# Layer 2's low-knot weights two columns at a time, and layer 0's record pass reading three parts side by side with VectorE summing them

## The chip, the cores and the metric

One core of one Trainium2 chip. The metric is the device time of one execution of the program in microseconds. Time before: 21968.16 us, the median of three runs (21961.81 to 21981.75).

## The reference

A graph network of four layers on 12,500 nodes of 32 features and 400,000 edges (sorted by destination), each layer followed by a residual addition and a layernorm. Two of the layers matter here.

Layer 0 is graph attention:

```python
s_src = h @ attn_w[:d]
s_dst = h @ attn_w[d:]
e = s_src[src] + s_dst[dst]
e = jnp.where(e >= 0, e, LEAKY_SLOPE * e)
m = jax.ops.segment_max(e, dst, num_segments=N)
ex = jnp.exp(e - m[dst])
denom = jax.ops.segment_sum(ex, dst, num_segments=N)
out = jax.ops.segment_sum(h[src] * (ex / denom[dst])[:, None], dst, num_segments=N)
```

Layer 2 is a spline convolution. For each edge, two pseudo-coordinates give weights on a 5 x 5 grid of knots (linear in each direction, so at most four are non-zero); each knot has its own 32 x 32 weight matrix. The message of an edge is the sum over knots of weight x (features of the destination node @ matrix of the knot), and messages are summed by source node.

## The kernel before

**Chunks.** After a sort of the edges by pairs of node blocks (98 blocks of 128 nodes), every pass runs over 944 chunks (`CHX`) of 512 edge places: 128 partitions by 4 columns (`TPC`). A pass is a block of five engine programs with semaphores between them. `staggered` (L1992) writes out each engine's order by hand: for every chunk it calls the given stages, each with its lag in chunks, unrolled over a ring of 8 (`DEEP`) or 4 (`RING`) inside a hardware loop. All of an engine's instructions run in that order, so a wait of one holds up those behind it.

**Reading node rows.** Node features that a chunk needs come from one block of 128 nodes. TensorE spreads the chunk's node numbers over the partitions (`spread_rows`, four matmuls of 128 columns, L163), VectorE compares them with the partition's number (`by_node`, L169) and gets a one-hot matrix of 128 nodes by 512 edges in bf16. TensorE then multiplies its 128 x 128 pieces, as weights, with the block's features. Features are fp32, held as three bf16 parts whose sum is the value, in `S_parts[P, NB, 3, SW]` (SW = 33: 32 features and a logit). The block is chosen by a register, which `load_blocks` fills for four chunks at a time.

**The record pass of layer 0** (names with `_sb`, L665 to L754) makes, for every place in source order, the row of its source node, and stores it in `s_src_rows`. For a chunk c:

- ScalarE `copy_idx` (L705) copies the chunk's column of record numbers; GpSimd `fetch` (L695) gathers the edge records with it by an indirect DMA; ScalarE `keep_rel` (L709, four chunks later) takes the node numbers out of them into a table that keeps all chunks; its semaphore `rel_ok` lets `copy_idx` go on to eight chunks further.
- TensorE runs `read` (L735) for chunk c-2 and then `spread_ids` (L163) for chunk c. `read` multiplies each of the four one-hot pieces with the three parts, one after the other, and adds them up in PSUM: twelve matmuls of 33 columns. It waits for the one-hots (`onT_ok`) and for a free one of two PSUM buffers (`rows_ok`).
- VectorE has one stage, `by_nodes` (L169).
- ScalarE `keep_rows` (L714, eight chunks after `copy_idx`) copies the sums from PSUM to SBUF, into a ring of eight slots. It waits for `read_ok` and for the slot's last store (`kept`), and SP's DMA queue stores the slot (L684).

The pass of layer 3 that writes `x3_src` (`emit`, names with `_xs`) reads 3 x 32 columns side by side with one matmul for each column of edges (L1195) and ScalarE keeps all 96 (L1213). The passes named `_pb` and `_fb` collect by source node (`collect_by_feature`), with a gather by GpSimd at L1309.

**The spline pass of layer 2** (L1624 to L1821) is one block as well. Per chunk TensorE has `by_weights` for chunk c-3, `turn_U` for c-1 and `read_nodes` for c. VectorE puts the node's features times the five knot weights of direction 0 into `U` (knots 0 to 3, 128 columns for each of the four edge columns) and `U_last` (knot 4, all four edge columns in one 128 x 128 tile); TensorE turns both round; ScalarE copies them to `U_lo` and `U_hi`. `by_weights` then multiplies, for each edge column j, `U_lo`'s piece with `w_lo` (L1742, 160 columns: five knots of direction 1 by 32 outputs) and adds `U_hi` times `w_hi[:, j]` (L1744). `w_hi` is zero but for the 32 rows of column j, so the one tile `U_hi` serves all four columns. The results stand in `ps_v`, one edge column every 256 floats (`VW`), two to a PSUM bank of 512. A matmul in fp32 shows as two records. VectorE multiplies `ps_v` by the weights of direction 1 (L1798) and adds up to messages.

Of the kernel before, what the change touches and what calls it, by code (L numbers as in the profile page):

```python
# [10 lines left out]
ALU = mybir.AluOpType  # L11
ACT = mybir.ActivationFunctionType
AX = mybir.AxisListType.X

P = 128
N = 12500
E = 400000
D = 32
NB = -(-N // P)
NP = NB * P  # L20
TPC = 4
CE = P * TPC
RING = 4
DEEP = 8
# [9 lines left out]
KS = 5  # L34
# [5 lines left out]
VW = 256  # L40


CHX = -(-((EP + (TPC - 1) * NB * NB + (CE - TPC) * NB) // CE + 1) // 16) * 16
# [8 lines left out]
SW = D + 1  # L52
# [4 lines left out]
def build(nc, t):  # L57

    with ExitStack() as top:
# [26 lines left out]
        def went_on(eng, signal):  # L86

            eng.sem_inc(signal, 1)
# [128 lines left out]
        with ExitStack() as placing:  # L217
# [38 lines left out]
            with ExitStack() as ctx:  # L256
# [26 lines left out]
                ps_r = psum(ctx, "ps_sort_r", 512)  # L283
# [381 lines left out]
        with ExitStack() as ctx:  # L665
            idx = sbuf(ctx, "idx_sb", [P, DEEP, 1], I32)
            rec = sbuf(ctx, "rec_sb", [P, DEEP, TPC, REC])
            onT = sbuf(ctx, "onT_sb2", [P, 2, CE], BF16)
            rows = sbuf(ctx, "rows_sb", [P, DEEP, TPC, SW])
            ps_i = [psum(ctx, f"ps_i_sb{k}", 512) for k in range(2)]  # L670
            ps_r = [psum(ctx, f"ps_r_sb{k}", 512) for k in range(2)]
            rec_in, kept = sems(ctx, "b_rec", DEEP), sems(ctx, "b_kept", DEEP)
            names = ("b_idx", "b_rel", "b_spread", "b_onT", "b_read", "b_rows", "b_tick")
            idx_ok, rel_ok, spread_ok, onT_ok, read_ok, rows_ok, tick = (sem(ctx, n) for n in names)
            dest = s_src_rows.rearrange("(c p) w -> c p w", p=P)
            with nc.Block() as block:
                @block.sync
                def _(sp):
                    for r in range(DEEP):
                        sp.sem_inc(kept[r], 16)  # L680

                    def store(c, u, r):
                        sp.wait_ge(rows_ok, c + 3)
                        sp.dma_start(dest[c], rows[:, r].rearrange("p j w -> p (j w)")).then_inc(kept[r], 16)  # L684

                    staggered(sp, (0, store), chunks=CHX, ring=DEEP)
                    for r in range(DEEP):
                        sp.wait_ge(kept[r], 16 * (CHX // DEEP + 1))

                @block.gpsimd  # L690
                def _(pool):
                    def fetch(c, u, r):
                        pool.wait_ge(idx_ok, c + 1)
                        pool.sem_inc(tick, 1)
                        pool.indirect_dma_start(rec[:, r].rearrange("p j w -> p (j w)"), None, edges_a,  # L695
                                                bass.IndirectOffsetOnAxis(ap=idx[:, r, :], axis=0)
                                                ).then_inc(rec_in[r], 16)

                    staggered(pool, (0, fetch), chunks=CHX, ring=DEEP)

                @block.scalar
                def _(act):
                    def copy_idx(c, u, r):
                        act.wait_ge(rel_ok, c + 1)
                        act.copy(idx[:, r, :], cols(idx_ba, c, 1)).then_inc(idx_ok, 1)  # L705

                    def keep_rel(c, u, r):
                        act.wait_ge(rec_in[r], came(u, 1, DEEP))
                        act.copy(cols(src_rel, c, TPC), rec[:, r, :, R_SRC]).then_inc(rel_ok, 1)  # L709

                    def keep_rows(c, u, r):
                        act.wait_ge(read_ok, c + 3)
                        act.wait_ge(kept[r], came(u, 1, DEEP))
                        act.copy(rows[:, r], ps_r[r % 2][:, 0:TPC * SW].rearrange("p (j w) -> p j w", j=TPC)  # L714
                                 ).then_inc(rows_ok, 1)

                    act.sem_inc(rows_ok, 2)
                    act.sem_inc(rel_ok, DEEP)
                    staggered(act, (0, copy_idx), (4, keep_rel), (8, keep_rows), chunks=CHX, ring=DEEP)

                @block.tensor
                def _(pe):
                    def spread_ids(c, u, r):
                        pe.wait_ge(rel_ok, c + DEEP + 1)
                        pe.wait_ge(onT_ok, c + 1)
                        spread_rows(pe, ps_i[r % 2], src_rel, c).then_inc(spread_ok, 1)

                    def read(c, u, r):
                        load_blocks(pe, blk_b, c, r, 1)
                        pe.wait_ge(onT_ok, c + 3)  # L730
                        pe.wait_ge(rows_ok, c + 1)
                        b = block_of(pe, r, 1)
                        for j in range(TPC):
                            for k in range(3):
                                last = pe.matmul(ps_r[r % 2][:, j * SW:(j + 1) * SW], onT[:, r % 2, j * P:(j + 1) * P],  # L735
                                                 S_parts[:, bass.ds(b, 1), k, :].rearrange("p o f -> p (o f)"),
                                                 start=k == 0, stop=k == 2)
                        last.then_inc(read_ok, 1)

                    staggered(pe, (2, read), (0, spread_ids), chunks=CHX, ring=DEEP)  # L740

                @block.vector
                def _(dve):
                    dve.sem_inc(onT_ok, 2)
                    dve.sem_inc(read_ok, 2)

                    def by_nodes(c, u, r):
                        dve.wait_ge(spread_ok, c + 1)
                        went_on(dve, dve_went_on)
                        dve.wait_ge(read_ok, c + 1)  # L750
                        by_node(onT[:, r % 2, :], ps_i[r % 2][:]).then_inc(onT_ok, 1)

                    staggered(dve, (0, by_nodes), chunks=CHX, ring=DEEP)
        clear_semaphores()  # L754


# [867 lines left out]
        with ExitStack() as ctx:  # L1624
# [32 lines left out]
            with nc.Block() as block:  # L1657
# [74 lines left out]
                def _(pe):  # L1732
# [4 lines left out]
                    def by_weights(c, u, r):  # L1737
                        pe.wait_ge(UT_ok, c + 1)
                        pe.wait_ge(VB_ok, c + 1)
                        for j in range(TPC):  # L1740
                            o = ps_v[r % 2][:, j * VW:j * VW + KS * D]
                            pe.matmul(o, U_lo[:, r % 2, j * P:(j + 1) * P], w_lo[:].rearrange("k a o -> k (a o)"),  # L1742
                                      start=True, stop=False)
                            last = pe.matmul(o, U_hi[:, r % 2, :], w_hi[:, j, :, :].rearrange("k a o -> k (a o)"),  # L1744
                                             start=False, stop=True)
                        last.then_inc(V_ok, 1)

                    def turn_U(c, u, r):
# [233 lines left out]
def came(u, n, ring=RING):  # L1982

    return u * (16 * n // ring) + 16 * n
# [60 lines left out]
```

## Time and profile before

| | |
|---|---|
| median of the runs | 21968.16 us |
| profiled execution, its own time | 21961.12 us |
| its span | 21959.4 us |
| TensorE busy | 18190.3 us (83%) |
| VectorE busy | 14912.7 us (68%) |
| GpSimd busy | 10813.1 us (49%) |
| ScalarE busy | 6064.6 us (28%) |
| TensorE's mean granted clock | 0.794 of full speed |

The passes run one after the other with a barrier between them, so each has its own bound, and the shares above are means over all. A row of the profile names the line of the kernel, the engine, the operation, and the tile that is written and those that are read. PE is TensorE (PEld its weight loads), DVE VectorE, ACT ScalarE, POOL GpSimd, SP SyncE. "Idle before" is the time in which the engine stood still ahead of an instruction, with who released it; "issue" there means that it waited for nothing that the profile shows.

### The profile page before, as it was taken

Reading aid. Unit: us, or ns where it says so; the run is one execution under the profiler, and the core shown is the slowest. Engines: PE = TensorE matmul, PEld = TensorE weight load, DVE = VectorE, ACT = ScalarE, POOL = GpSimd, SP = SyncE. Lnnn points to the kernel's source line nnn. Section 1 sums busy time; section 2 is a strip of 40 time slices with the busy share of each in tenths; the row PEclk is TensorE's granted clock in tenths of the full one; section 3 lists DMA queues with packets and bytes.
Section 4 is the critical chain, followed back from the end, with each engine's and each line's share of the span. In section 5 each row is a group of like instructions: output and inputs, shape, how many; then the busy total and the mean of one; then the engine's idle time right before and its main releaser. Section 6 shows DMA issues by size and latency. Waiting matters only on the chain. (4 is left out here: it accounts for less than half of the span.)

```text
span 21959.4 us, 646255 instructions
## 1 busy us (share of the span) xinstructions
PE 18190.3 (83%) x170338; PEld 15607.1 (71%) x170339; DVE 14912.7 (68%) x35240; ACT 6064.6 (28%) x21497; POOL 10813.1 (49%) x12590
## 2 busy tenths in 40 slices
PE   9887877778888879888899998779999987778433
PEld 9777777766667767767777777667999986555322
DVE  7777777765459978865555555666888876656665
ACT  0111111113335532224433332113444431134211
POOL 0677777776656656610033334762222247700575
PEclk9655555555569999989999999998999999955555
DMA  3000000003356664444477775342333321312223
GB/s 121 20 24 24 24 24 24 24 23 86 89 109 170 170 127 125 124 106 183 183 221 229 229 228 155 102 88 61 84 84 85 84 68 49 48 59 84 73 70 57
DMA packets 2158238, 2163.01 MB, mean 99 GB/s; under 512 B 365594, under 2 KB 1863514, under 8 KB 2150490
## 3 DMA queue, kind: packets, MB, share of 16 engines
q1 hardware_dynamic: 1634906, 1330.94, 19.8%
q0 software_dynamic: 387328, 769.26, 15.6%
q10 hardware_dynamic: 135936, 61.93, 1.0%
q8 instruction: 39, 0.64, 0.0%
q14 instruction: 29, 0.24, 0.0%
HBM read 1330.55 MB, written 830.18 MB: 98 GB/s over the span
## 5 line engine op out<-in xcount | busy, mean ns | idle before, releaser
L498 POOL DMA_INDIRECT edges_a<-rec_s,slot x3136 | 3296.0, 1051 | 1590.6 <-issue 1579.0
L1411 POOL DMA_INDIRECT rows<-flow_src,idx x944 | 905.9, 960 | 3076.6 <-ACT idx L1421 3053.5
L557 PE MATMUL ps_l<-places,onT_s 98*128 98x98 f32 x6272 | 1932.6, 452 | 0.0
L1247 POOL DMA_INDIRECT rows_xd<-x_src,idx_xd x944 | 1015.9, 1076 | 1616.8 <-ACT idx_xd L1257 1405.9
L557 PEld LDWEIGHTS ps_l<-places,onT_s 98*128 98x128 f32 x6272 | 1723.0, 336 | 33.5 <-issue 0.2
L1742 PE MATMUL ps_v<-w_lo,U_lo 128*128 128x160 f32 x7552 | 1721.1, 310 | 0.0
L1744 PE MATMUL ps_v<-w_hi,U_hi 128*128 128x160 f32 x7552 | 1642.5, 299 | 0.0
L1497 DVE TENSOR_TENSOR pre<-ps_h,rows 128x512 f32<-128x512 f32 x944 | 652.8, 691 | 940.5 <-PE ps_h L1462 921.3
L930 POOL DMA_INDIRECT rows_e<-s_src_rows,idx_e x944 | 1010.2, 1070 | 548.3 <-issue 354.7
L836 PE MATMUL ps_s_sa<-ident,rows_sa 128*128 128x128 f32 x7552 | 1097.7, 289 | 198.2 <-DVE s_max L872 126.0
L612 DVE TENSOR_TENSOR picked<-ps_l,on_src_s 128x392 f32<-128x392 f32 x784 | 444.0, 566 | 1191.0 <-PE ps_l L559 1191.0
L1332 PE MATMUL ps_s_pb<-on_pb,rows_pb 128*32 128x128 f32 x7552 | 958.9, 273 | 339.7 <-DMA rows_pb<-spline_msgs,idx_pb 287.6
L1744 PEld LDWEIGHTS ps_v<-w_hi,U_hi 128*128 128x128 f32 x7552 | 1230.9, 190 | 0.0
L1332 PE MATMUL ps_s_fb<-on_fb,rows_fb 128*65 128x128 f32 x7552 | 980.2, 276 | 285.9 <-DMA rows_fb<-flow_back,idx_fb 225.3
L169 DVE TENSOR_SCALAR onT_sb<-ps_i_sb,node_id 128x512 bf16<-128x512 f32 x944 | 708.4, 750 | 743.8 <-PE ps_i_sb L163 734.8
L1270 PE MATMUL ps_s_xd<-rows_xd,on_xd 128*128 128x96 bf16 x3776 | 462.1, 273 | 905.3 <-DMA rows_xd<-x_src,idx_xd 835.6
L1742 PEld LDWEIGHTS ps_v<-w_lo,U_lo 128*128 128x128 f32 x7552 | 1205.0, 190 | 0.0
L799 POOL DMA_INDIRECT rows_sa<-s_src_rows,idx_sa x944 | 890.8, 944 | 627.8 <-ACT idx_sa L813 354.8
L548 PE MATMUL ps_same<-onT_sb 98*128 98x128 bf16 x3136 | 475.0, 306 | 854.5 <-ACT onT_sb L514 854.5
L695 POOL DMA_INDIRECT rec_sb<-edges_a,idx_sb x944 | 890.1, 943 | 580.6 <-issue 306.6
L836 PEld LDWEIGHTS ps_s_sa<-ident,rows_sa 128*128 128x128 f32 x7552 | 920.6, 191 | 357.6 <-DVE s_max L872 253.9
L970 PE MATMUL ps_s_e<-on_e,H_e 128*33 128x128 f32 x7552 | 1025.7, 280 | 158.7 <-DVE sums_T L133 127.1
(284 smaller groups left out, 48712.6 us busy)
## 6 DMA issues: line engine op xcount, KB each, us to landing
flow_src<-rows_fs SPq DMA_DIRECT2D x944, 256.0 KB
onT<-dst_one_hots SPq DMA_DIRECT2D x1888, 128.0 KB
flow_back<-H SPq DMA_DIRECT2D x944, 130.0 KB
dst_one_hots<-onT_sa SPq DMA_DIRECT2D x944, 128.0 KB
onT_e<-dst_one_hots SPq DMA_DIRECT2D x944, 128.0 KB
rec<-edges_a SPq DMA_DIRECT2D x1888, 64.0 KB
x_src<-rows_xs SPq DMA_DIRECT2D x944, 96.0 KB
s_src_rows<-rows_sb SPq DMA_DIRECT2D x944, 66.0 KB
```

The costliest lines, as they stand in the source:

```text
L498: pool.indirect_dma_start(rows_a, bass.IndirectOffsetOnAxis(ap=slot[:, r, j:j + 1], axis=0), rec[:, r, j, :], None).then_inc(scattered[r], 16)
L557: pe.matmul(ps_l[r % 2][:, j * NB:(j + 1) * NB], onT[:, r % RING, j * P:(j + 1) * P], before, start=True, stop=False)
L695: pool.indirect_dma_start(rec[:, r].rearrange("p j w -> p (j w)"), None, edges_a, bass.IndirectOffsetOnAxis(ap=idx[:, r, :], axis=0)).then ...
L799: pool.indirect_dma_start(rows[:, r].rearrange("p j w -> p (j w)"), None, s_src_rows, bass.IndirectOffsetOnAxis(ap=idx[:, r, :], axis=0)). ...
L836: last = pe.matmul(ps_s[r % 2][:, j * P:(j + 1) * P], rows[:, r, j, D:D + 1].to_broadcast([P, P]), ident[:], start=True, stop=True)
L930: pool.indirect_dma_start(rows[:, r].rearrange("p j w -> p (j w)"), None, s_src_rows, bass.IndirectOffsetOnAxis(ap=idx[:, r, :], axis=0)). ...
L970: last = pe.matmul(ps_s[r % 2][0:D + 1, 0:P], H[:, r % RING, j, :], on[:, r, j, :], start=j == 0, stop=j == TPC - 1)
L1247: pool.indirect_dma_start(rows[:, r].rearrange("p j w -> p (j w)"), None, source, bass.IndirectOffsetOnAxis(ap=idx[:, r, :], axis=0)).then ...
L1332: last = pe.matmul(ps_s[r % 2][0:width, 0:P], rows[:, r, j, :], on[:, r, j, :], start=j == 0, stop=j == TPC - 1)
L1411: pool.indirect_dma_start(rows[:, r, :], None, flow_src, bass.IndirectOffsetOnAxis(ap=idx[:, r, :], axis=0)).then_inc(rows_in[r], 16)
L1742: pe.matmul(o, U_lo[:, r % 2, j * P:(j + 1) * P], w_lo[:].rearrange("k a o -> k (a o)"), start=True, stop=False)
L1744: last = pe.matmul(o, U_hi[:, r % 2, :], w_hi[:, j, :, :].rearrange("k a o -> k (a o)"), start=False, stop=True)
```

## The change

In the record pass the three parts are read by one matmul of 99 columns for each edge column, without adding them up in PSUM. VectorE takes over from ScalarE: a new stage `sum_parts` reduces the three parts to one out of PSUM into the ring of slots. It stands in VectorE's order ahead of `by_nodes`, three chunks behind it. ScalarE's `keep_rows` is gone. In layer 2, the `U_hi` matmul is made once for two edge columns (320 columns, written in two pieces of 160 of the same PSUM bank) and first; the two `U_lo` matmuls add to it.

```diff
--- before.py
+++ after.py
@@ -708,15 +708,8 @@
                         act.wait_ge(rec_in[r], came(u, 1, DEEP))
                         act.copy(cols(src_rel, c, TPC), rec[:, r, :, R_SRC]).then_inc(rel_ok, 1)
 
-                    def keep_rows(c, u, r):
-                        act.wait_ge(read_ok, c + 3)
-                        act.wait_ge(kept[r], came(u, 1, DEEP))
-                        act.copy(rows[:, r], ps_r[r % 2][:, 0:TPC * SW].rearrange("p (j w) -> p j w", j=TPC)
-                                 ).then_inc(rows_ok, 1)
-
-                    act.sem_inc(rows_ok, 2)
                     act.sem_inc(rel_ok, DEEP)
-                    staggered(act, (0, copy_idx), (4, keep_rel), (8, keep_rows), chunks=CHX, ring=DEEP)
+                    staggered(act, (0, copy_idx), (4, keep_rel), chunks=CHX, ring=DEEP)
 
                 @block.tensor
                 def _(pe):
@@ -731,10 +724,9 @@
                         pe.wait_ge(rows_ok, c + 1)
                         b = block_of(pe, r, 1)
                         for j in range(TPC):
-                            for k in range(3):
-                                last = pe.matmul(ps_r[r % 2][:, j * SW:(j + 1) * SW], onT[:, r % 2, j * P:(j + 1) * P],
-                                                 S_parts[:, bass.ds(b, 1), k, :].rearrange("p o f -> p (o f)"),
-                                                 start=k == 0, stop=k == 2)
+                            last = pe.matmul(ps_r[r % 2][:, j * 3 * SW:(j + 1) * 3 * SW], onT[:, r % 2, j * P:(j + 1) * P],
+                                             S_parts[:, bass.ds(b, 1), :, :].rearrange("p o k f -> p (o k f)"),
+                                             start=True, stop=True)
                         last.then_inc(read_ok, 1)
 
                     staggered(pe, (2, read), (0, spread_ids), chunks=CHX, ring=DEEP)
@@ -750,7 +742,15 @@
                         dve.wait_ge(read_ok, c + 1)
                         by_node(onT[:, r % 2, :], ps_i[r % 2][:]).then_inc(onT_ok, 1)
 
-                    staggered(dve, (0, by_nodes), chunks=CHX, ring=DEEP)
+                    def sum_parts(c, u, r):
+                        dve.wait_ge(read_ok, c + 3)
+                        went_on(dve, dve_went_on)
+                        dve.wait_ge(kept[r], came(u, 1, DEEP))
+                        dve.tensor_reduce(rows[:, r], ps_r[r % 2][:, 0:TPC * 3 * SW].rearrange(
+                            "p (j k f) -> p j f k", j=TPC, k=3), AX, ALU.add).then_inc(rows_ok, 1)
+
+                    dve.sem_inc(rows_ok, 2)
+                    staggered(dve, (3, sum_parts), (0, by_nodes), chunks=CHX, ring=DEEP)
         clear_semaphores()
 
 
@@ -1737,12 +1737,14 @@
                     def by_weights(c, u, r):
                         pe.wait_ge(UT_ok, c + 1)
                         pe.wait_ge(VB_ok, c + 1)
-                        for j in range(TPC):
-                            o = ps_v[r % 2][:, j * VW:j * VW + KS * D]
-                            pe.matmul(o, U_lo[:, r % 2, j * P:(j + 1) * P], w_lo[:].rearrange("k a o -> k (a o)"),
-                                      start=True, stop=False)
-                            last = pe.matmul(o, U_hi[:, r % 2, :], w_hi[:, j, :, :].rearrange("k a o -> k (a o)"),
-                                             start=False, stop=True)
+                        for h in range(0, TPC, 2):
+                            both = ps_v[r % 2][:, h * VW:(h + 2) * VW].rearrange("p (j v) -> p j v", j=2)[:, :, 0:KS * D]
+                            pe.matmul(both, U_hi[:, r % 2, :], w_hi[:, h:h + 2, :, :].rearrange("k j a o -> k j (a o)"),
+                                      start=True, stop=False, skip_group_check=True)
+                            for j in range(h, h + 2):
+                                last = pe.matmul(ps_v[r % 2][:, j * VW:j * VW + KS * D], U_lo[:, r % 2, j * P:(j + 1) * P],
+                                                 w_lo[:].rearrange("k a o -> k (a o)"),
+                                                 start=False, stop=True, skip_group_check=True)
                         last.then_inc(V_ok, 1)
 
                     def turn_U(c, u, r):
```

## Rows read from the trace of the kernel before

**Rows 1.** Stretches: record pass, layer 3's emit, spline pass; us, busy, clock, DMA.

```profile
core 0: us, PE busy (x) PEld busy (x) DVE busy (x) ACT busy (x) POOL busy (x), PEclk, DMA share, GB/s
...
4955.00:6410.00 1455.00, 1208.09 (x15104) 926.13 (x15104) 708.56 (x945) 482.33 (x2832) 890.07 (x944) 0.50 0.40 86
...
19380.00:20490.00 1110.00, 916.56 (x7552) 637.98 (x7552) 708.39 (x944) 452.22 (x944) 0.00 (x0) 0.50 0.25 84
...
14996.00:17932.00 2936.00, 2933.24 (x31124) 2922.30 (x31123) 2394.93 (x5661) 1177.16 (x3772) 868.02 (x2820) 1.00 0.30 84
```

**Rows 2.** By tile: count, ns min/median/max, first and last start.

```profile
L163 PE MATMUL ps_i_sb<-identb,src_rel x3776: 268/286/314, 4959.5 to 6406.2; 128*128 128x128 bf16 x199
...
L163 PE MATMUL ps_i_xs<-identb,src_rel x3776: 283/314/314, 19380.6 to 20485.9; 128*128 128x128 bf16 x199
...
L1309 POOL DMA_INDIRECT rows_pb<-spline_msgs,idx_pb x944: 940/945/13424, 17936.3 to 19216.8; - x189
```

**Rows 3.** The record pass by line: busy us, mean ns, idle before and releasers.

```profile
L695 POOL DMA_INDIRECT rec_sb<-edges_a,idx_sb x944 | 890.1, 943 | 580.6 <-issue 306.6 <-ACT idx_sb L705 274.0
...
L735 PE MATMUL ps_r_sb<-S_parts,onT_sb 128*128 x11328 | 679.1, 195 | 240.0 <-issue 165.4 <-ACT rows_sb L714 35.6 <-DVE onT_sb L169 9.0
...
L714 ACT COPY rows_sb<-ps_r_sb 128x132 f32<-128x132 f32 x944 | 253.6, 269 | 849.3 <-PE ps_r_sb L735 797.9 <-issue 51.2
```

**Rows 4.** Timeline of the record pass, weight loads of three steps: start us, us.

```profile
5518.85 0.61 PEld L735 LDWEIGHTS ps_r_sb<-S_parts,onT_sb 128*128 128x128 bf16 x12 [0.26 <-issue]
...
5519.45 0.51 PEld L163 LDWEIGHTS ps_i_sb<-identb,src_rel 128*128 x4
...
5520.19 0.61 PEld L735 LDWEIGHTS ps_r_sb<-S_parts,onT_sb 128*128 128x128 bf16 x12 [0.23 <-issue]
```

**Rows 5.** Timeline of layer 3's emit pass.

```profile
20001.32 0.29 PEld L1195 LDWEIGHTS ps_x_xs<-X_parts,onT_xs 128*128 128x128 bf16 x4 [0.69 <-issue]
...
20001.54 0.44 PEld L163 LDWEIGHTS ps_i_xs<-identb,src_rel 128*128 x4
...
20001.62 0.63 PE L163 MATMUL ps_i_xs<-identb,src_rel 128*128 128x128 bf16 x4
...
20002.19 0.29 PEld L1195 LDWEIGHTS ps_x_xs<-X_parts,onT_xs 128*128 128x128 bf16 x4 [0.21 <-issue]
...
20002.40 0.75 DVE L169 TENSOR_SCALAR onT_xs<-ps_i_xs,node_id 128x512 bf16<-128x512 f32 x1 [0.59 <-PE ps_i_xs L163]
```

**Rows 6.** VectorE's instructions by form: busy, mean ns.

```profile
L618 DVE TENSOR_REDUCE place_of<-picked 128x4 f32<-128x392 f32 x784 | 430.1, 549 | 0.1
...
L593 DVE TENSOR_REDUCE shifts_s<-ps_u 128x4 f32<-128x12 f32 x490 | 77.3, 158 | 0.0
...
L1033 DVE TENSOR_TENSOR tmp<-X 128x3136 f32<-128x3136 f32 x4 | 13.7, 3425 | 0.1
...
L1027 DVE TENSOR_REDUCE small<-X 128x98 f32<-128x3136 f32 x4 | 13.7, 3420 | 0.1
```

**Rows 7.** Timeline of VectorE in the pass after the record pass.

```profile
7302.31 0.74 DVE L169 TENSOR_SCALAR onT_sa<-ps_i_sa,node_id 128x512 bf16<-128x512 f32 x1
...
7302.97 0.15 DVE L872 TENSOR_TENSOR s_max<-s_max,top_s 128x1 f32 x1
```

**Rows 8.** Timeline of GpSimd in layer 2's collecting pass.

```profile
18607.19 0.94 POOL L1309 DMA_INDIRECT rows_pb<-spline_msgs,idx_pb  x1 [0.30 <-issue]
```

**Rows 9.** DMA issues: KB each, us to landing.

```profile
spline_msgs<-msg ACTq DMA_DIRECT2D x944, 64.0 KB, 1.6
```

**Rows 10.** Timeline of TensorE, spline pass and layer 1; the group of L1456.

```profile
16001.05 0.43 PE L1742 MATMUL ps_v<-w_lo,U_lo 128*128 128x160 f32 x2
...
16001.32 0.43 PE L1744 MATMUL ps_v<-w_hi,U_hi 128*128 128x160 f32 x2
...
12502.34 1.02 PE L1456 MATMUL ps_h<-w_c,recT 128*128 128x512 f32 x2
...
L1456 PE MATMUL ps_h<-w_c,recT 128*128 128x512 f32 x1888 | 969.3, 595 | 0.8 <-ACT recT L1426 0.7
```

## The prediction

> **What bounds the kernel now.** I cut the execution into passes and read one row of stretches for each pass of interest [rows 1]. The spline pass of layer 2 has TensorE busy for 2933 of 2936 us at a granted clock of 1.00: TensorE is its bound and nothing else matters there. The record pass of layer 0 (1455 us) is less plain: TensorE 83% busy at a clock of 0.50 (its 1.2 GHz level), GpSimd 61%, VectorE 49%, ScalarE 33%. First matmul to last [rows 2] it takes (6406.2 - 4959.5) / 943 = 1.534 us for a chunk, of 944.
>
> Who waits for whom in it [rows 3]: ScalarE's copy of the rows waits 797.9 us for TensorE; TensorE hardly ever waits for either (35.6 and 9.0 us). Its own idle time is mostly put down to its issue, that is to its sequencer: 165.4 us, 0.175 us for a chunk. So the record pass is TensorE's too, counting its instruction supply. Within a chunk [rows 4] the twelve row matmuls' weight loads take 0.61 us before those of the spreading start (5518.85 to 5519.45), and chunk follows chunk in 1.34 us (to 5520.19) when no sequencer gap falls in it. 1.34 + 0.175 is 1.52: that accounts for the pass.
>
> **Part 1, the record pass: what is removed from TensorE.** Twelve matmuls of 33 columns become four of 99: the same 396 columns, eight weight loads and eight matmuls fewer, and one address to work out instead of three. I needn't model that, since the last pass of the same form already runs it: in layer 3's emit pass four matmuls of 96 columns read the parts side by side, also at clock 0.50 [rows 1]. There the first spreading load follows the first reading load by 0.22 us (20001.32 to 20001.54), and a chunk can follow in 0.87 us (to 20002.19) [rows 5]. So a gap-free chunk costs TensorE 1.34 - (0.61 - 0.22) = 0.95 us, with gaps 1.12 us. That pass as a whole takes (20485.9 - 19380.6) / 943 = 1.172 us [rows 2]. Per chunk TensorE stops being the bound if anything else needs over 1.12.
>
> **What VectorE gains.** One sum of 396 elements to 132, out of PSUM. The nearest rows [rows 6]: a reduction of 392 from SBUF takes 549 ns, one of 12 from PSUM, in groups of three, 158 ns. The slope between them is 391 / 380 = 1.03 ns for an element, so 158 + 384 x 1.03 = 554 ns; I take 0.56. That the groups are short should cost nothing: 98 groups take as long as an elementwise operation on the same 3136 elements (3420 against 3425 ns), and the 12 elements in threes show no excess either. Back to back VectorE pays less than these durations: a comparison of 0.74 us is followed after 0.66 us [rows 7]. So VectorE needs about 0.66 + 0.48 = 1.14 us for a chunk.
>
> **What ScalarE loses, and GpSimd gets.** The copy of the rows (269 ns) leaves ScalarE; with it goes the wait for TensorE that stood ahead of the next index copy. GpSimd waited 274.0 us for that index [rows 3]. Without it ScalarE depends only on its own gathers, and GpSimd can issue at its own pace: 0.94 us and a gap of 0.30, so 1.24 to 1.25 us for a chunk, as in the layer 2 collecting pass [rows 8]. Its gather takes the same 943 ns in the record pass [rows 3]. It is a floor that the change does not touch.
>
> **The added waits.** On VectorE the sum of chunk c-3 stands ahead of the comparison of chunk c. Its wait for the read is long satisfied; its wait for the slot (stored eight chunks, 10 us, before) is covered, since a store of 64 KB lands in 1.6 us [rows 9]. The new wait that matters is TensorE's: read(c) needs sum(c-2), for the two PSUM buffers, and the sum now queues behind a comparison. That closes a loop over two chunks: reading load to the comparison of the chunk spread with it, 1.08 us (20001.32 to 20002.40, [rows 5]); 0.66 until the sum behind it starts; 0.56 for the sum; about 0.15 to hand over (an estimate: in the same rows the spreading ends at 20001.62 + 0.63 = 20002.25 and VectorE starts at 20002.40). 2.45 us for two, 1.22 for one. SP's queue gets the same stores by another hand, and the DMA engines are 0.40 busy [rows 1]: nothing there.
>
> **The sum for part 1.** Four clocks for a chunk: TensorE 1.12, VectorE 1.14, the loop 1.22, GpSimd 1.25. They lie close, and every pass shown runs somewhat above its largest one, because sequencer gaps and branches do not all fall into slack. I take 1.31, a choice: 0.06 above GpSimd's floor. The collecting pass, whose floor is the same 1.25, measures (19216.8 - 17936.3) / 943 = 1.358 [rows 2]; that is my upper value, 1.25 the lower. Gain: (1.534 - 1.31) x 944 = 211 us; between 166 and 268. I keep TensorE's clock at 0.50, since the emit pass, with the same shape of work, is granted that too [rows 1].
>
> **Part 2, layer 2's weights.** The columns that TensorE streams stay the same: four times 160 become two times 320. Two records of 160 columns take 0.27 us (16001.05 to 16001.32), 135 ns each; one of 512 columns takes 1.02 - 0.59 = 0.43 us [rows 10]. The columns alone, two cycles each at 2.4 GHz, are 133.3 and 426.7 ns, so a record costs some 2 to 3 ns beside them, and the weight loads, of one size in both, are not on the path, or the pitch would not go with the columns. Sixteen records become twelve: at most 4 x 2 x 944 = 8 us less, at least nothing. I take 5. Nothing waits differently: both orders need the same semaphore first, and VectorE (2395 us of 2936) has room [rows 1].
>
> **Sum.** The profiled execution took 21961.1 us (span 21959.4). 21961 - 211 - 5 = 21745. The median of the runs shown, 21968.2, lies 7 us above that execution, so I forecast 21750 us. A measurement of this kernel can tell about 0.2% (44 us) from no change.
>
> **Rivals.**
>
> *GpSimd paces the pass with interruptions.* The collecting pass's gathers have the same median as here, 945 ns, but one of them took 13.4 us [rows 2]; if VectorE's added work brings such stretches to the record pass, the chunk costs 1.36 to 1.42: gain 166 to 108 us, time 21800 to 21855. Against it: with VectorE reading PSUM, as here before and after, the 944 gathers average 943 ns [rows 3].
>
> *Strided reading.* The sum's innermost step is 33 floats in PSUM; no row of before has that. If each element cost two turns, the sum takes 0.15 + 2 x 396 x 1.03 = 0.96 us, VectorE 0.66 + 0.88 = 1.54 us: no gain in part 1, time 21965. What speaks for this is the Trainium skill: "SBUF — State Buffer", in its section on the DMA port swizzle, says that PSUM is held in lines of two floats and that non-contiguous patterns slow matmuls markedly. By it the sum could well cost this double; no row here tests a step this wide, only that groups of three cost nothing when contiguous.
>
> *Slower: VectorE becomes the bound.* One mechanism: the sum costs more than 0.96 us, because of the step and of closing 132 groups, in place of a 0.27 us copy on an engine that had room. From there each further 0.1 us costs 94 us. At 1.2 us a chunk costs 0.66 + 1.12 = 1.78 us and the time is 21963 + 0.246 x 944 = 22195. For it: the sum puts a PSUM-reading instruction of unshown pattern on the path that TensorE waits for. Against: the rate of all its rows near 1.04 ns an element.
>
> *The part of layer 2 does nothing*: 5 us, inside the noise either way.
>
> **Chances.** 0.62 for the forecast (21690 to 21790), 0.20 for GpSimd interrupted, 0.08 for strided at no gain, 0.06 for slower, 0.04 for a gain beyond 21690 (a floor lower than shown, or a higher clock). The range leaves out that last case, the slower one and most of the strided: 21685 to 21860. Faster by over 0.2%: 0.62 + 0.20 + 0.04 + a little of the strided, 0.87. Same 0.07. Slower 0.06.
>
> **What would show it.** Right: the record pass ends about 210 us earlier; TensorE's idle time there names VectorE's sum; the new reduction averages near 560 ns; GpSimd's gathers come 1.25 to 1.3 us apart and its waits for the index are gone; layer 2's pass stays within 10 us of 2936 at full clock. Wrong: a reduction above 0.9 us, gathers above 1 us on average, or a record pass with TensorE still never waiting.

## The result and the profile after

21730.1 us, the median of four runs (21718.99 to 21747.27), against 21965.0 us for the kernel before, measured beside it (21941.91 to 21981.75): a ratio of 0.9894, 95% interval 0.9877 to 0.9912. The forecast was 21750, in a range from 21685 to 21860. The profiled execution took 21747.3 us (span 21745.6), 213.9 us less than the one of before.

First the stretches of the record pass and of the spline pass, in the columns of [rows 1]:

```profile
4937.00:6203.00 1266.00, 946.74 (x7552) 675.61 (x7552) 1125.61 (x1889) 346.88 (x1888) 890.73 (x944) 0.50 0.50 99
14780.00:17708.00 2928.00, 2924.91 (x27362) 2614.49 (x27360) 2396.81 (x5662) 1169.20 (x3772) 868.77 (x2822) 1.00 0.30 84
```

In the record pass TensorE goes from 15104 instructions to 7552 and from 1208 us busy to 947. VectorE goes from 709 to 1126 us, 89% of the stretch: now the busiest engine. The clock is 0.50 as before. The spline pass still has TensorE busy without a gap.

The tiles, in the form of [rows 2] (ns min/median/max, then the first and the last start, which give the length of a pass):

```profile
L163 PE MATMUL ps_i_sb<-identb,src_rel x3776: 283/287/314, 4941.3 to 6199.1; 128*128 128x128 bf16 x199
...
L749 DVE TENSOR_REDUCE rows_sb<-ps_r_sb x944: 556/560/571, 4945.2 to 6201.7; 128x132 f32<-128x396 f32 x189
...
L695 POOL DMA_INDIRECT rec_sb<-edges_a,idx_sb x944: 938/944/984, 4938.4 to 6170.7; - x189
...
L1745 PE MATMUL ps_v<-w_lo,U_lo x7552: 299/299/474, 14784.5 to 17705.6; 128*128 128x160 f32 x199
```

The record pass takes 6199.1 - 4941.3 = 1257.8 us (1446.7 before), 1.334 us for a chunk: 189 us less. The spline pass takes 2921.1 us (2931.2 in the execution of before, by the same matmuls, 14998.5 to 17929.6): 10 us less. The sum of both is 199 us; the other 15 us are wandering of passes that the change does not touch. The sort alone, from its first scatter to its last, takes 4232.5 us in place of 4250.5, and over the profiles below anywhere between 4219 and 4254. That is why the experiments are read from the lengths of the two changed passes, which repeat within a few us (the record pass of before takes 1446.7 and 1451.2, that of the change 1257.8, 1259.4 and 1257.8), and not from the totals.

The record pass by line, in the form of [rows 3]:

```profile
L695 POOL DMA_INDIRECT rec_sb<-edges_a,idx_sb x944 | 890.7, 944 | 373.6 <-issue 212.0 <-ACT idx_sb L705 161.6
L169 DVE TENSOR_SCALAR onT_sb<-ps_i_sb,node_id 128x512 bf16<-128x512 f32 x944 | 705.8, 748 | 138.9 <-PE ps_i_sb L163 134.9 <-issue 3.5
...
L727 PE MATMUL ps_r_sb<-S_parts,onT_sb 128*128 x3776 | 483.6, 280 | 310.9 <-DVE rows_sb L749 269.4 <-issue 6.5
```

TensorE, which hardly waited for anybody before, now waits 269.4 us for VectorE's sum (588 times), and VectorE in turn 134.9 us for TensorE's spreading. Two engines that wait for each other, neither of them full: that is how a loop looks. GpSimd waits 161.6 us for its index, where it was 274.0: less, but not gone. Of these waits 46.7 us fall into the 85 us from 6080 to 6165, at the end of the pass; `lag2_deep` below takes that up.

The loop itself, in the timeline of the pass (start us, us, engine, line; rows of other engines left out):

```profile
5500.37 0.75 DVE L169 TENSOR_SCALAR onT_sb<-ps_i_sb,node_id 128x512 bf16<-128x512 f32 x1 [0.31 <-PE ps_i_sb L163]
...
5501.04 0.56 DVE L749 TENSOR_REDUCE rows_sb<-ps_r_sb 128x132 f32<-128x396 f32 x1
...
5501.85 0.30 PEld L727 LDWEIGHTS ps_r_sb<-S_parts,onT_sb 128*128 128x128 bf16 x4 [0.71 <-issue]
5501.86 0.51 PE L727 MATMUL ps_r_sb<-S_parts,onT_sb 128*128 x4 [0.53 <-DVE rows_sb L749]
...
5502.20 0.48 PEld L163 LDWEIGHTS ps_i_sb<-identb,src_rel 128*128 x4
...
5503.02 0.75 DVE L169 TENSOR_SCALAR onT_sb<-ps_i_sb,node_id 128x512 bf16<-128x512 f32 x1 [0.29 <-PE ps_i_sb L163]
```

From the comparison at 5500.37 to the sum is 0.67 us; the sum takes 0.56; 0.25 us after its end (5501.60) TensorE loads for the reading (5501.85); 1.17 us later the next comparison starts (5503.02) that waited for TensorE. 2.65 us for two chunks, 1.325 for one, against 1.334 measured over the pass.

### The profile page after: what moved, and what is told of

It is laid out like the page before. It is cut to its first block and busy times, and to the rows that moved or that the text cites. A ratio compares the mean times of both kernels' runs of the same rounds, so it can differ in the third digit from the quotient of the medians.

```text
span 21745.6 us, 621945 instructions
## 1 busy us (share of the span) xinstructions
PE 17919.2 (82%) x159010; PEld 15057.6 (69%) x159011; DVE 15323.0 (70%) x36184; ACT 5913.7 (27%) x20553; POOL 10815.1 (50%) x12590
## 5 line engine op out<-in xcount | busy, mean ns | idle before, releaser
L1742 PE MATMUL ps_v<-w_hi,U_hi 128*128 128x320 f32 x3776 | 1403.8, 453 | 0.0
L1745 PE MATMUL ps_v<-w_lo,U_lo 128*128 128x160 f32 x7552 | 1334.4, 299 | 0.0
L169 DVE TENSOR_SCALAR onT_fs<-ps_i_fs,node_id 128x512 bf16<-128x512 f32 x944 | 708.7, 751 | 645.2 <-PE ps_i_fs L163 645.2
L1309 POOL DMA_INDIRECT rows_pb<-spline_msgs,idx_pb x944 | 986.6, 1045 | 327.4 <-issue 215.3
L1332 PEld LDWEIGHTS ps_s_pb<-on_pb,rows_pb 128*32 128x32 f32 x7552 | 764.2, 110 | 542.7 <-issue 214.2
```

The source lines that it names most:

```text
L1309: pool.indirect_dma_start(rows[:, r].rearrange("p j w -> p (j w)"), None, source, bass.IndirectOffsetOnAxis(ap=idx[:, r, :], axis=0)).then ...
L1332: last = pe.matmul(ps_s[r % 2][0:width, 0:P], rows[:, r, j, :], on[:, r, j, :], start=j == 0, stop=j == TPC - 1)
L1742: pe.matmul(both, U_hi[:, r % 2, :], w_hi[:, h:h + 2, :, :].rearrange("k j a o -> k j (a o)"), start=True, stop=False, skip_group_check=True)
L1745: last = pe.matmul(ps_v[r % 2][:, j * VW:j * VW + KS * D], U_lo[:, r % 2, j * P:(j + 1) * P], w_lo[:].rearrange("k a o -> k (a o)"), start ...
```

## The experiments

Two theories could explain 1.33 us for a chunk. By **L**, the loop: TensorE's reading waits for a PSUM buffer which VectorE frees late, since the sum of chunk c-3 stands behind a comparison. By **D**, VectorE's own work: it is 89% busy, and the pass cannot go faster than it does. Where no ratio is given, the numbers are those of one execution. All pass lengths below are from the first to the last start of the spreading matmuls (record pass) or of the `U_lo` matmuls (spline pass), as above.

### rec_alone: the record pass of the change with the spline pass of before

```diff
-                        for h in range(0, TPC, 2):
...
+                        for j in range(TPC):
+                            o = ps_v[r % 2][:, j * VW:j * VW + KS * D]
+                            pe.matmul(o, U_lo[:, r % 2, j * P:(j + 1) * P], w_lo[:].rearrange("k a o -> k (a o)"),
+                                      start=True, stop=False)
+                            last = pe.matmul(o, U_hi[:, r % 2, :], w_hi[:, j, :, :].rearrange("k a o -> k (a o)"),
+                                             start=False, stop=True)
```

> The record pass changed as in the change, layer 2's matmuls as before. Pass lengths are from the first to the last start of the spreading (L163) in the record pass, and of the U matmuls in the spline pass. Theory: nearly the whole gain sits in the record pass: 1258 us as with the whole change (1447 before), spline pass 2931 us as before; total about 190 us under before (ratio 0.991). Rival: the two parts help each other, or part of the gain came from elsewhere (the sort pass was 18 us shorter in the profile of after): then the record pass is not 1258 or the total gains clearly less than 190.

Measured: 21772.1 us against 21994.7, a ratio of 0.9900 (0.9884 to 0.9917). The record pass took 1259.4 us, the spline pass 2931.6. Within what a total can tell, all of the gain comes from the record pass; the two parts do not touch each other. One line of this profile matters beyond that, the stretch of its record pass:

```profile
4932.00:6196.00 1264.00, 947.07 (x7552) 676.29 (x7552) 1124.80 (x1887) 346.40 (x1883) 890.50 (x944) 1.00 0.54 99
```

The granted clock is 1.00 here and 0.50 in the profile of the change, for the same instructions, and the pass is equally long. The pace of the matmuls tells which of the two levels it really had. Four spreading matmuls of 128 columns in this record pass, and in the pass after it, which has 1.00 in both profiles:

```profile
5500.64 0.66 PE L163 MATMUL ps_i_sb<-identb,src_rel 128*128 128x128 bf16 x4
...
7000.92 0.39 PE L163 MATMUL ps_i_sa<-identb,dst_rel 128*128 128x128 bf16 x4
```

In the profile of the change the same two take 0.66 and 0.39 us as well. So TensorE paces through this record pass as at the slower level in both executions, and the 1.00 is most likely a matter of the profile's record: this profile has no clock event before 6209 us and shows 1.00 for all of the sort as well, where that of the change falls to 0.50 at 675 us.

### spline_alone: the spline pass of the change with the record pass of before

The edit is the last hunk of the diff alone, the one in layer 2.

> Only layer 2's matmuls changed, record pass as before (1447 us). Theory, each record costs about 2.3 ns over its columns and four of sixteen are saved: spline pass 2931 to 2921 us. Rival, the columns alone count: 2931 us. Total within noise of before either way.

Measured: record pass 1451.2 us, spline pass 2921.3 us (2931.2 before): 10 us. The total of that execution, 22012.3 us against 21994.7, shows nothing of it; 10 us are 0.05%.

### lag2: the sum two chunks behind the comparison, not three

```diff
-                    staggered(dve, (3, sum_parts), (0, by_nodes), chunks=CHX, ring=DEEP)
+                    staggered(dve, (2, sum_parts), (0, by_nodes), chunks=CHX, ring=DEEP)
```

> The change, but VectorE sums chunk c-2 instead of c-3 ahead of comparing chunk c, so that the read of chunk c no longer waits for a sum that stands behind the comparison of c. Theory L (the record pass at 1.334 us a chunk is held by the loop over two chunks sum, read, spreading, comparison, sum, 2.65 us): the loop is cut, GpSimd's 1.25 us becomes the bound, and since GpSimd issued its gathers over 1232 us the pass takes about 1240 us instead of 1258. Theory D (VectorE's own work and its instruction supply hold the pass): unchanged, 1258 us. Theory G (GpSimd and the gathers already hold it): unchanged too, with GpSimd never ahead.

Measured: a record pass of 1236.9 us, 21 us less, and 21744.9 us against 21994.7, 0.9888 (0.9871 to 0.9904).

```profile
L163 PE MATMUL ps_i_sb<-identb,src_rel x3776: 283/287/314, 4932.0 to 6168.9; 128*128 128x128 bf16 x199
```

VectorE does exactly the same work, only in another order. That is for L and against D. The total can't tell it from the change's own 0.9894; the length of the pass does.

### four_psum: four PSUM buffers for the rows, order unchanged

```diff
-            ps_r = [psum(ctx, f"ps_r_sb{k}", 512) for k in range(2)]
+            ps_r = [psum(ctx, f"ps_r_sb{k}", 512) for k in range(4)]
...
-                        sp.wait_ge(rows_ok, c + 3)
+                        sp.wait_ge(rows_ok, c + 5)
...
-                    dve.sem_inc(rows_ok, 2)
+                    dve.sem_inc(rows_ok, 4)
```

(and `ps_r[r % 4]` in the reading and the sum)

> The change, with four PSUM buffers for the read rows instead of two (order of VectorE as in the change). Theory L: the read of chunk c waits for sum c-4 only, the loop stretches over four chunks and is cut as well: about 1240 us. Theory D: 1258 us. If lag2 and this agree, it is the loop and not the order of VectorE's work as such.

Measured: 1235.9 us (the execution took 21723.4). It opens the loop by another way than `lag2` and arrives within a microsecond of it. L holds; D is refuted: the same VectorE work fits into 1.31 us for a chunk. What is then left is not VectorE either, which is busy for 1126 of some 1240 us; it is looked for below.

### sum_twice: the suspected term doubled

```diff
+                        dve.tensor_reduce(twice[:, r % 2], ps_r[r % 2][:, 0:TPC * 3 * SW].rearrange(
+                            "p (j k f) -> p j f k", j=TPC, k=3), AX, ALU.add)
                         dve.tensor_reduce(rows[:, r], ps_r[r % 2][:, 0:TPC * 3 * SW].rearrange(
```

> The change, with the sum made twice (the first time into a tile that nobody reads): VectorE's added work doubled. Theory L: the loop gets 0.48 longer for two chunks, 3.13 / 2 = 1.57 us a chunk, and VectorE itself 0.67 + 2 x 0.48 = 1.63; the larger holds: 1.63, pass 1535 us, so slower than before in the record pass (1447) by 88 us and in total by about 0.35%. If VectorE already held the pass at 1.33 (theory D, which lag2 spoke against), it would be 1.33 + 0.48 = 1.81: 1710 us.

Measured: a record pass of 1521.8 us, 1.614 for a chunk. The second of the two sums by line (busy us, mean ns; the first averages 562 ns), and the stretch:

```profile
L752 DVE TENSOR_REDUCE rows_sb<-ps_r_sb 128x132 f32<-128x396 f32 x942 | 528.6, 561 | 0.0
```

```profile
4926.00:6452.00 1526.00, 945.81 (x7548) 675.63 (x7548) 1521.66 (x2828) 345.63 (x1883) 890.29 (x944) 1.00 0.41 82
```

Here VectorE is the bound, 1521.7 of 1526 us busy. By the prediction's terms a comparison and two sums are 0.66 + 2 x 0.48 = 1.62 us, which bears out its 1.14 for one sum. So the prediction's slower rival has a real mechanism, and its point of decision can be read off: one sum of 0.56 us keeps VectorE below the other clocks, two of them cost 264 us and eat the whole gain of the pass. The total did not do what its pass did: 21973.7 us against 21966.9 (1.0002, 0.9993 to 1.0012), where +0.35% was expected; in the profiled execution the passes that no edit touches are together some 70 us shorter than in that of before (the sort by 32, `xd` by 19). Why they are, the runs do not settle.

### dve_keeps: only the handover, without the merged matmuls

TensorE makes twelve matmuls of 33 columns as before, and VectorE instead of ScalarE copies the rows.

```diff
-                            last = pe.matmul(ps_r[r % 2][:, j * 3 * SW:(j + 1) * 3 * SW], onT[:, r % 2, j * P:(j + 1) * P],
...
+                            for k in range(3):
+                                last = pe.matmul(ps_r[r % 2][:, j * SW:(j + 1) * SW], onT[:, r % 2, j * P:(j + 1) * P],
...
-                        dve.tensor_reduce(rows[:, r], ps_r[r % 2][:, 0:TPC * 3 * SW].rearrange(
-                            "p (j k f) -> p j f k", j=TPC, k=3), AX, ALU.add).then_inc(rows_ok, 1)
+                        dve.tensor_copy(rows[:, r], ps_r[r % 2][:, 0:TPC * SW].rearrange("p (j w) -> p j w", j=TPC)
+                                        ).then_inc(rows_ok, 1)
```

> Twelve matmuls of 33 columns as before, but VectorE (not ScalarE) copies the 132 sums out of PSUM, at the place where the change puts its sum; ScalarE only copies indices and keeps node numbers. Layer 2 as in the change. Theory (TensorE's matmuls and their instruction supply held the pass of before at 1.53 us a chunk; ScalarE's wait ahead of the index was a consequence): the pass stays near 1440 us (1447 before) although GpSimd's wait for the index goes. Rival (the gain came from freeing ScalarE and so GpSimd): it falls toward 1260 us.

Measured: 1417.7 us (the execution took 21942.6), 29 less than before and 160 more than with the merged matmuls. By line and by tile:

```profile
L728 PE MATMUL ps_r_sb<-S_parts,onT_sb 128*128 x11305 | 677.6, 195 | 208.8 <-issue 176.3 <-DVE rows_sb L750 0.3
```

```profile
L163 PE MATMUL ps_i_sb<-identb,src_rel x3776: 268/286/314, 4962.8 to 6380.4; 128*128 128x128 bf16 x199
...
L695 POOL DMA_INDIRECT rec_sb<-edges_a,idx_sb x944: 938/944/986, 4959.9 to 6190.1; - x189
```

TensorE's waits are again put down to its own issue (176.3 us; for VectorE 0.3), and it paces the pass at 1417.7 / 943 = 1.503 us. GpSimd, no longer held by a ScalarE that waits for TensorE, ends 190 us ahead of it. The handover frees GpSimd; what brings the other 160 us is the merged reading. That has eight matmuls fewer for a chunk and one address in place of three; no run separates the two.

### act_keeps: the merged matmuls, ScalarE keeps one part

```diff
+                    def keep_rows(c, u, r):
+                        act.wait_ge(read_ok, c + 3)
+                        act.wait_ge(kept[r], came(u, 1, DEEP))
+                        act.copy(rows[:, r], ps_r[r % 2][:, 0:TPC * 3 * SW].rearrange(
+                            "p (j k w) -> p j k w", j=TPC, k=3)[:, :, 0, :]).then_inc(rows_ok, 1)
...
-                    staggered(dve, (3, sum_parts), (0, by_nodes), chunks=CHX, ring=DEEP)
+                    staggered(dve, (0, by_nodes), chunks=CHX, ring=DEEP)
```

> Four matmuls of 99 columns as in the change, but ScalarE copies the 132 values of the first part alone from PSUM, at the place of before; VectorE only compares. The second and third part are left out of the rows. Theory: TensorE needs about 1.12 us a chunk and VectorE 0.66, so GpSimd's 1.25 holds the pass: 1236 to 1260 us, its index waits partly back. Rival (freeing ScalarE was needed for the gain): well above 1260 us.

Measured: 1232.3 us (the execution took 21745.8), and the stretch:

```profile
4940.00:6178.00 1238.00, 947.12 (x7552) 676.45 (x7552) 708.40 (x944) 449.74 (x2827) 890.85 (x944) 0.50 0.52 102
```

VectorE is 57% busy, and the pass is only 5 us shorter than with the loop opened. The sum on VectorE costs next to nothing once it does not hold TensorE. That ScalarE has a copy again costs nothing either, so freeing it was not needed for the gain; but this kernel leaves two of the three parts out of the rows, and what a sum elsewhere would cost is not shown. Something else stops at 1232 to 1237 us in all three.

### lag2_deep: more gathers under way

```diff
-                    staggered(act, (0, copy_idx), (4, keep_rel), chunks=CHX, ring=DEEP)
+                    staggered(act, (0, copy_idx), (7, keep_rel), chunks=CHX, ring=DEEP)
```

(and the sum two chunks behind, as in `lag2`)

> lag2, with ScalarE keeping node numbers seven chunks behind its index copies instead of four, so that up to three more gathers are under way. In lag2 GpSimd issues at 1.255 us a chunk for 880 chunks and at 1.98 us for the last 64, and waits for the index there. Theory S (in the last 64 chunks all partitions gather one and the same row, and the DMA engines are full, 1.02 of their time): more gathers under way bring nothing, pass 1237 us as in lag2. Theory W (the wait of four chunks for a landing holds the end): the last 64 chunks come down toward 1.25 us, pass about 1190 us.

In `lag2` the gathers start 1.255 us apart for the first 880 chunks and 1.984 us apart for the last 64. With more under way the last 64 come at 1.870 us, and the pass takes 1232.3 us: 5 us. So it is not latency that too short a window leaves open. The DMA traffic in the middle and at the end of the pass, `lag2` (packets, MB, share of the 16 engines, 100 us each; queue 0 carries the gathers), shows what it is:

```profile
q0 software_dynamic: 2529, 5.19, 31.3%
...
q0 software_dynamic: 1530, 3.14, 90.6%
```

A packet occupies an engine for 0.313 x 1600 / 2529 = 0.198 us in the middle and 0.906 x 1600 / 1530 = 0.947 us at the end, with no more bytes in it. The chunks at the end hold nothing but padding (64 is a round count: the pitch changes at chunk 887), and the `min` of L627 clamps the record number of every padding place to one row, the last group of the table: 128 partitions fetch the same 512 bytes, chunk after chunk.

The change itself hardly pays for that. Held by its loop at 1.33 us, its reading falls behind the gathers: the lead of GpSimd over the sums (from the start of a chunk's gather to that of its sum) grows from 7 us to 77 at chunk 880, and the slow gathers at the end use it up to 31 (6170.7 to 6201.7). `lag2`, with a lead of 7 us up to there, pays 64 x (1.984 - 1.255) = 47 us. So opening the loop brings 21 us and not the 0.08 us a chunk between 1.334 and 1.255.

### lag2_spread: padding gathers over 128 rows

```diff
-                        dve.memset(last_group[:], float(GX - 1))
+                        dve.tensor_scalar(last_group[:], node_id[:, 0:1], -1.0, float(GX - 1), ALU.mult, ALU.add)
```

(and the sum two chunks behind)

> lag2, with the row that padding places gather made different for each partition (last row minus partition, all of them padding rows) instead of one row for all. Theory S: the last 64 chunks lose their slow gathers in every gathering pass; record pass 1237 to about 1195 us; the excess of the last 64 over the chunks before in lag2 is, per pass, 64 x (0.73, 0.51, 0.33, 0.12, 0.30, 0.22, 0.31) us = 161 us in all, so the total falls by up to 160 us, to about 21585 against lag2's 21745. If the slow end has another cause (many descriptors with no work between them, the end of the loop): no change, 21745.

Measured: **21467.4 us** against 22011.3, a ratio of 0.9751 (0.9735 to 0.9768): faster than both kernels. Expected was a total of about 21585, at most 160 us under `lag2`; it is 277 us under it. The end of the record pass, `lag2` above and this one below:

```profile
6060.00:6160.00 100.00, 56.65 (x384) 34.20 (x383) 59.87 (x95) 17.34 (x95) 44.81 (x48) 0.50 1.02 64
```

```profile
6060.00:6130.00 70.00, 56.61 (x448) 40.15 (x448) 66.08 (x113) 20.27 (x110) 52.52 (x56) 0.50 0.45 107
```

The DMA engines go from saturated (1.02) at 64 GB/s to 0.45 at 107. The last 64 gathers now come at 1.251 us, the pass takes 1184.7 us, 1.256 for a chunk: GpSimd's floor, reached. The same edit shortens the other passes that gather with padding; from the first to the last start of a TensorE tile of each, in us:

| pass | record | attention, source `sa` | `e` | collecting `fb` | collecting `pb` | `xd` |
|---|---|---|---|---|---|---|
| `lag2` | 1236.9 | 1508.8 | 1528.9 | 1251.1 | 1280.4 | 1357.5 |
| `lag2_spread` | 1184.7 | 1465.4 | 1500.2 | 1205.7 | 1188.7 | 1338.7 |

By the starts of the gathers themselves, the last 64 chunks of the seven gathering passes became 171 us shorter in all; the expectation had 161. What it had left out lies ahead of them: in `pb` the first 880 chunks fell from 1182.9 to 1120.4 us and in `fb` from 1139.9 to 1123.8, while in the record pass they stayed (1103.5 and 1103.8). These 880 chunks have 450,560 places for 400,000 edges, so clamped places stand among them too; that they are the cause there fits, since nothing else was changed, but how many a gather has was not looked at. The edit asks that the last 128 rows of the table be padding, as they are with this data.

### before_spread: the same edit in the kernel before

> The kernel before the change, with nothing but the padding rows spread over partitions. Theory S: the same saving as between lag2 and lag2_spread in the gathering passes that are alike in both (about 225 us in total outside the record pass), and in the record pass what its slow end cost (its last twelfth took 1.84 us a chunk against 1.50: about 25 us): about 250 us, ratio 0.9885 (0.986 to 0.991). If the gain of lag2_spread needed the change's faster record pass: clearly less.

Measured: 21698.7 us against 21992.9, 0.9868 (0.9852 to 0.9885): at least about as much as the change itself brings (0.9877 to 0.9912; the two intervals still meet). Its record pass takes 1418.6 us, 28 less, and still has TensorE as its bound:

```profile
4940.00:6363.00 1423.00, 1208.79 (x15104) 926.48 (x15104) 708.77 (x944) 483.56 (x2827) 888.03 (x944) 1.00 0.35 88
```

1418.6 us is what `dve_keeps` took (1417.7). Of the 1446.7 us of before, 28 to 29 were thus padding gathers for which TensorE waited at the end: freed from ScalarE's queue, GpSimd gets there 190 us early and hides them; spread, they are not slow in the first place. The clock in this row is 1.00 where it was 0.50 in the kernel before [rows 1]; as in `rec_alone`, TensorE's pace is the same (busy for 1209 and 1208 us, four spreading matmuls in 0.66 us in both), and the first clock event of this profile stands at 6374 us, behind the pass.

### hi_apart: the change's order in layer 2, but sixteen records

```diff
-                            both = ps_v[r % 2][:, h * VW:(h + 2) * VW].rearrange("p (j v) -> p j v", j=2)[:, :, 0:KS * D]
-                            pe.matmul(both, U_hi[:, r % 2, :], w_hi[:, h:h + 2, :, :].rearrange("k j a o -> k j (a o)"),
-                                      start=True, stop=False, skip_group_check=True)
+                            for j in range(h, h + 2):
+                                pe.matmul(ps_v[r % 2][:, j * VW:j * VW + KS * D], U_hi[:, r % 2, :],
+                                          w_hi[:, j, :, :].rearrange("k a o -> k (a o)"),
+                                          start=j == h, stop=True, skip_group_check=True)
```

> The change, but in layer 2 the U_hi matmuls are made one by one, 160 columns each, in the change's order (two U_hi, then two U_lo). Sixteen records again. Theory: the 10 us are saved by having four records fewer: spline pass 2931 us. Rival, the order does it (the first matmul of a chunk, or two matmuls in a row with the same weights): 2921 us.

Measured: a spline pass of 2931.5 us, the length of before. What brings the 10 us is the smaller number of records and not their order: 10.4 / (944 x 4) = 2.8 ns for each record saved.

## Why the prediction was right, point by point

**TensorE and its sequencer as the bound of before**: right. `dve_keeps` and `before_spread` leave TensorE's twelve matmuls alone and stop at 1.503 us for a chunk, although GpSimd could go at 1.25. The working reached 1.52 from 1.34 and 0.175; the pass's 1.534 held 0.03 us a chunk of something that the working had put down to TensorE too: the padding gathers at the end. TensorE's new clock of 1.12 was not put to the test, since in no run with merged matmuls is TensorE the bound.

**What the sum costs**: right. 560 ns, estimated at 554 and taken as 0.56. The strided rival falls: with an innermost step of 33 floats out of PSUM, 396 elements take what the slope of [rows 6] gives for contiguous ones. VectorE's 1.14 for a chunk stands as well (`sum_twice`). The Trainium skill, "SBUF — State Buffer", in its section on the DMA port swizzle, ties the penalty of non-contiguous PSUM patterns to matmuls; these runs show none of it for VectorE's reading at this step.

**GpSimd's floor**: right in size, 1.25 us, and not touched by the change. A whole pass comes down to it only in `lag2_spread`. The forecast named GpSimd as the largest of the four clocks and put 0.06 us on top; in fact another of the four was the largest. That GpSimd's waits for the index would be gone was wrong: 161.6 of 274.0 us are left, part of them at the slow end.

**The loop**: this is the step that failed, by its size. Its terms 1.08, 0.66, 0.56 and 0.15 measured 1.17, 0.67, 0.56 and 0.25. The way from the reading load to the comparison had been taken from the emit pass [rows 5], where the spreading loads follow after 0.22 us; here they follow after 0.35 (5501.85 to 5502.20), of which 0.04 come back on the way to the comparison. The handover of 0.15 had been read from TensorE to VectorE and used for the other direction, from VectorE to TensorE; that direction had no row, and why it takes 0.10 longer is not shown. 0.20 us in two chunks makes 1.325 out of 1.22, above GpSimd, and 1.334 against the 1.31 taken: 189 us of gain in place of 211.

**1.31, for the wrong reason.** The 0.06 us above the largest clock were taken for gaps that do not fall into slack, with the collecting pass's 1.358 as the upper value. That pass was slow for its padding places: spread, its gathers take 1200.4 / 943 = 1.273 by the same measure, one of 13.4 us among them, and its matmuls 1188.7 / 943 = 1.261; the record pass of `lag2_spread` takes 1.256. These two passes, without such a loop and without same-row gathers, thus run 0.01 to 0.02 us above GpSimd's floor, not 0.06 to 0.1. The two mistakes, a loop too short and an allowance too large, nearly cancel: that the forecast fell so close was luck.

**GpSimd interrupted by VectorE**: it did not come. The longest gather in the record pass took 984 ns (rows of `L695` above); the single one of 13.4 us in the collecting pass stays in every profile. The gathers are slow at the end of the pass only, for another reason.

**Layer 2**: 10 us, where 5 were taken and 8 was the upper end. A record costs 2.8 ns beside its columns rather than 1.3. Small, but outside its own bounds. The working had read 2 to 3 ns a record and then put 2 into its upper bound; with 3 it would have been 11 us. [rows 10] give durations to 10 ns, which is coarse for such a difference.

**The clock at 0.50**: right, and by the pace of the spreading matmuls right in `rec_alone` too, whose profile says 1.00.

## What to carry to other kernels

Where small matmuls wait for their own issue and addresses, read the parts side by side and let an idle engine sum them: TensorE's busy time fell by 261 us though no column was saved. When a stage moves to another engine, draw the loop that frees its double buffer and price each handover in the direction in which it goes; here one chunk less of lag, or two more buffers, gave back 21 us that the busy shares did not show. And look at the pitch of a pass by its stretches: gathers slow in a last fifteenth, averaged away in every row, led to an edit that was worth at least about as much as the change (294 us in `before_spread`, 139 of them from that last fifteenth). And hold a granted clock against the pace of matmuls of one shape before reasoning from it.

## What was not expected of the hardware

- Gathers of one and the same row: 128 partitions that fetch the same 512 bytes, chunk after chunk, take the DMA engines 0.947 us for a packet in place of 0.198; the last 64 gathers come 1.984 us apart in place of 1.255, at a DMA share of 1.02 with less traffic (64 against 106 GB/s in the middle of the pass). Why the same row is slow, the runs do not tell.
- The profile's granted clock and the pace of the matmuls can disagree for a whole pass. The record pass has 0.50 in most executions and 1.00 in three (`rec_alone`, `sum_twice`, `before_spread`), whose profiles have no clock event ahead of its end; TensorE's busy time is the same (946 to 947 us for the merged matmuls, 1208 to 1209 for the twelve), and four spreading matmuls take 0.66 us at either, against 0.39 in the next pass. The runs do not show why the events are missing.
- VectorE reads PSUM with a step of 33 floats at the rate of contiguous elements (560 ns for 396).
